# Static pad rows, overlapping last tiles and 28 extra products ahead of the expert tiles

## What was changed

The pad rows are now written once, early and at fixed places: the first 128 rows of each expert's part, and the end blocks as before, in two transfers in place of fifteen. GpSimd waits for both ahead of its first layer norm, since the scatters now overwrite what the pads have filled. An expert's last tile no longer reads past its end: its first row is moved back (at most to the start of the expert's part), so that it overlaps the tile before. The rows that are computed a second time get a mask on their row number, so that the output scatter leaves them out; TensorE spreads the overlap over the partitions by a small product, and VectorE forms the masked numbers tile by tile. Behind the count, TensorE does 28 products of 128x242 that nobody reads, into a bank that is then free. The declarations of the new tiles and semaphores are left out here.

```diff
...
@@ -228,14 +234,6 @@
 
             return 0 <= t - back < n
 
-
-        def write_pads(eng, experts):
-
-            eng.wait_ge(s_pads, 2)
-            eng.wait_ge(r_start, 1)
-            for e in experts:
-                first = eng.value_load(pad_row[0:1, e:e + 1], min_val=e * CAP, max_val=e * CAP + N)
-                eng.dma_start(region_d[bass.ds(first, 128), :], pads[:, :]).then_inc(d_pads, 16)
 
         block = ctx.enter_context(nc.Block())
 
@@ -263,14 +261,13 @@
                          W2.rearrange("e (c h) o -> h (e c) o", h=128)).then_inc(l_ffn, 16)
             sp.dma_start(b1_in[:, :], b1.rearrange("e (c h) -> (e c) h", h=128)).then_inc(l_ffn, 16)
             sp.wait_ge(s_pads, 2)
-            for n in range(XT):
-                sp.dma_start(region_d[E * CAP + n * 128:E * CAP + (n + 1) * 128, :], pads[:, :]).then_inc(d_extra, 16)
-
-            write_pads(sp, range(0, E // 2))
+            sp.dma_start(region_d[0:E * CAP, :].rearrange("(e r) c -> r e c", r=CAP)[0:128, :, :],
+                         pads[:, :].unsqueeze(1).to_broadcast([128, E, ROW])).then_inc(d_pads, 16)
+            sp.dma_start(region_d[E * CAP:E * CAP + XT * 128, :].rearrange("(n r) c -> r n c", r=128),
+                         pads[:, :].unsqueeze(1).to_broadcast([128, XT, ROW])).then_inc(d_pads, 16)
 
             sp.wait_ge(d_rows, 16 * B)
-            sp.wait_ge(d_pads, 16 * E)
-            sp.wait_ge(d_extra, 16 * XT)
+            sp.wait_ge(d_pads, 32)
             sp.wait_ge(r_row, 1)
             for s in range(NT):
                 u = s % RING
@@ -321,7 +318,10 @@
                                pattern=[[128 // EG, EG]], channel_multiplier=-1).then_inc(s_power, 1)
             pool.iota(col_iota[:, :], pattern=[[1, EF * EG]], base=1, channel_multiplier=0, **fl).then_inc(s_colio, 1)
             pool.iota(base_row[:, :, :], pattern=[[0, 4], [CAP, E]], base=0, channel_multiplier=0, **fl).then_inc(s_colio, 1)
+            pool.iota(part0[:, :], pattern=[[0, 1]], base=0, channel_multiplier=1, **fl).then_inc(s_colio, 1)
             pool.memset(seen[:, 0, :], 0.0).then_inc(s_colio, 1)
+            pool.iota(base_e[:, :], pattern=[[CAP, E]], base=0, channel_multiplier=0, **fl).then_inc(s_colio, 1)
+            pool.memset(lim[:, E:E + 1], float(E * CAP + XT * 128)).then_inc(s_colio, 1)
             pool.memset(pads[:, 0:2 * D], 0.0).then_inc(s_pads, 1)
             pool.iota(pads[:, 2 * D:ROW].bitcast(I32), pattern=[[0, 1]], base=NOROW, channel_multiplier=0).then_inc(s_pads, 1)
             pool.iota(rows[0:L, :, 2 * D:ROW].bitcast(I32).rearrange("p b a -> p (b a)"), pattern=[[L, B]], base=0,
@@ -374,6 +374,8 @@
                 pool.indirect_dma_start(region_d, bass.IndirectOffsetOnAxis(pos[0:L, b:b + 1], 0), rows[0:L, b, :], None,
                                         bounds_check=E * CAP - 1, oob_is_err=False).then_inc(d_rows, 16)
 
+            pool.wait_ge(s_rowid, 1)
+            pool.wait_ge(d_pads, 32)
             pool.wait_ge(l_rows, 16 * N_ROWS)
             norm1(0)
             norm1(1)
@@ -392,8 +394,9 @@
 
             for s in range(NT):
                 u = s % RING
+                pool.wait_ge(f_si, s + 1)
                 pool.wait_ge(f_y, s + 1)
-                pool.indirect_dma_start(out, bass.IndirectOffsetOnAxis(xg[:, u, 2 * D:ROW].bitcast(I32), 0), y_out[:, u, :], None,
+                pool.indirect_dma_start(out, bass.IndirectOffsetOnAxis(sidx[:, s:s + 1], 0), y_out[:, u, :], None,
                                         bounds_check=N - 1, oob_is_err=False).then_inc(f_sca[u], 16)
             for u in range(RING):
                 pool.wait_ge(f_sca[u], 16 * len(range(u, NT, RING)))
@@ -496,8 +499,6 @@
 
             act.wait_ge(f_b1, 1)
             act.activation(b1T[:, :], psT[:, 0, 0:E * FC], ACT.Identity).then_inc(f_b1T, 1)
-
-            write_pads(act, range(E // 2, E))
 
             act.wait_ge(r_eid, 1)
             act.wait_ge(f_b1T, 1)
@@ -795,12 +796,20 @@
                 link(ins, r_chain, rl)
 
             dve.wait_ge(r_cnt, 1)
-            dve.tensor_copy(pad_row[0:1, :], psU[0:1, E:2 * E]).then_inc(r_start, 1)
             ne, tiles, skip = (cnt[0:1, n, :] for n in range(3))
-            rlink(dve.tensor_copy(ne, psU[0:1, 0:E]))
-            rlink(dve.tensor_tensor(cmpt[0:1, :, :], ne.unsqueeze(2).to_broadcast([1, E, B - 1]),
-                                    tile_starts[0:1, :].unsqueeze(1).to_broadcast([1, E, B - 1]), ALU.is_gt))
-            rlink(dve.tensor_reduce(tiles, cmpt[0:1, :, :], AX.X, ALU.add))
+            dve.tensor_copy(ne, psU[0:1, 0:E]).then_inc(r_chain, 1)
+            rl[0] += 1
+            dve.tensor_scalar(dlim[0:1, 0, :], psU[0:1, 0:E], -128.0, 0.0, ALU.add, ALU.max).then_inc(r_chain, 1)
+            rl[0] += 1
+            dve.wait_ge(r_chain, 1)
+            dve.tensor_tensor(cmpt[0:1, :, :], ne.unsqueeze(2).to_broadcast([1, E, B - 1]),
+                              tile_starts[0:1, :].unsqueeze(1).to_broadcast([1, E, B - 1]), ALU.is_gt).then_inc(r_chain, 1)
+            rl[0] += 1
+            dve.wait_ge(r_chain, 2)
+            rlink(dve.tensor_tensor(lim[0:1, 0:E], dlim[0:1, 0, :], base_e[0:1, :], ALU.add))
+            dve.tensor_reduce(tiles, cmpt[0:1, :, :], AX.X, ALU.add).then_inc(r_chain, 1)
+            rl[0] += 1
+            rlink(dve.tensor_tensor(dlim[0:1, 1, :], lim[0:1, 1:E + 1], lim[0:1, 0:E], ALU.subtract))
             dve.tensor_scalar(skip, tiles, -128.0, float(CAP), ALU.mult, ALU.add).then_inc(r_chain, 1)
             rl[0] += 1
             rlink(dve.tensor_tensor_scan(tscan[0:1, :], ones_e[0:1, :], tiles, 0.0, ALU.mult, ALU.add))
@@ -808,10 +817,23 @@
                                     tile_iota[0:1, :].unsqueeze(2).to_broadcast([1, NT, E]), ALU.is_le))
             dve.tensor_reduce(tab[0:1, 0, :], past[0:1, 0, :, :], AX.X, ALU.add).then_inc(r_chain, 1)
             rl[0] += 1
-            rlink(dve.tensor_tensor(past[0:1, 1, :, :], past[0:1, 0, :, :], skip.unsqueeze(1).to_broadcast([1, NT, E]), ALU.mult))
+            dve.tensor_tensor(past[0:1, 1, :, :], past[0:1, 0, :, :], skip.unsqueeze(1).to_broadcast([1, NT, E]),
+                              ALU.mult).then_inc(r_chain, 1)
+            rl[0] += 1
+            dve.wait_ge(r_chain, rl[0] - 1)
             dve.tensor_scalar(eid[0:1, :], tab[0:1, 0, :], float(E - 1), None, ALU.min).then_inc(r_eid, 1)
-            rlink(dve.tensor_reduce(tab[0:1, 1, :], past[0:1, 1, :, :], AX.X, ALU.add))
-            dve.tensor_tensor(row0[0:1, :], tab[0:1, 1, :], tile_rows[0:1, :], ALU.add).then_inc(r_row, 1)
+            dve.tensor_tensor(past[0:1, 2, :, :], past[0:1, 0, :, :], dlim[0:1, 1, :].unsqueeze(1).to_broadcast([1, NT, E]),
+                              ALU.mult).then_inc(r_chain, 1)
+            rl[0] += 1
+            dve.wait_ge(r_chain, rl[0])
+            rlink(dve.tensor_reduce(tab[0:1, 1:3, :], past[0:1, 1:3, :, :], AX.X, ALU.add))
+            rlink(dve.tensor_tensor(tab[0:1, 3, :], tab[0:1, 1, :], tile_rows[0:1, :], ALU.add))
+            dve.scalar_tensor_tensor(out=row0[0:1, :], in0=tab[0:1, 2, :], scalar=lim[0:1, 0:1], in1=tab[0:1, 3, :],
+                                     op0=ALU.add, op1=ALU.min).then_inc(r_row, 1)
+            dve.wait_ge(r_row, 1)
+            dve.tensor_tensor(again[0:1, :], tab[0:1, 3, :], row0[0:1, :], ALU.subtract).then_inc(r_again, 1)
+            dve.wait_ge(r_mask, 1)
+            rlink(dve.tensor_scalar(mask[:, :], psO[:, 0:NT], part0[:, 0:1], float(NOROW), ALU.is_gt, ALU.mult))
 
             dve.wait_ge(l_ffn, 48)
             dve.wait_ge(f_b1T, 1)
@@ -836,6 +858,7 @@
                                             b1T[:, bass.ds(e * FC + c, 1)], 0.0, ALU.add, ALU.max)
                 ins.then_inc(f_hV, 1)
                 dve.wait_ge(f_ld[u], 16 * (s // RING + 1))
+                dve.tensor_tensor(sidx[:, s:s + 1], xg[:, u, 2 * D:ROW].bitcast(I32), mask[:, s:s + 1], ALU.bitwise_or).then_inc(f_si, 1)
                 dve.tensor_tensor(resid[:, u, :], xg[:, u, 0:D], b2_bc[:, bass.ds(e * D, D)], ALU.add).then_inc(f_rs, 1)
                 if s > 0:
                     finish_rows(s - 1)
@@ -960,7 +983,7 @@
             rank_at = {b0 + nb + 10: g for g, (b0, nb) in enumerate(GROUPS)}
 
             pe.wait_ge(l_rows, 16 * N_ROWS)
-            pe.wait_ge(s_colio, 3)
+            pe.wait_ge(s_colio, 6)
             for t in range(STEPS):
                 p, par, even = t // 2, t // 2 % 2, t % 2 == 0
                 if has(t, 0):
@@ -1029,9 +1052,10 @@
 
             pe.wait_ge(r_seen, NG)
             pe.wait_ge(s_h1, B)
-            pe.matmul(psU[0:1, 0:E], ones_bf[0:L, 0:1], seen[0:L, NG, :], start=True, stop=True)
-            pe.matmul(psU[0:1, E:2 * E], ones_bf[0:L, 0:1], seen[0:L, NG, :], start=True, stop=False)
-            pe.matmul(psU[0:1, E:2 * E], ones_bf[0:1, 0:1], base_row[0:1, 0, :], start=False, stop=True).then_inc(r_cnt, 1)
```

(27 more changed lines are left out.)

## The program it belongs to

```python
h = _L0_tok_ref(x, W, b, gamma, beta)                  # (32, 121, 128)
h = h + _L0_attn_ref(_layernorm(h), edge_index, ...)   # 8 heads of 16, softmax over 121 keys
h = h + _L0_ffn_ref(_layernorm(h), Wr, br, W1, b1, W2, b2)

def _L0_ffn_ref(x, Wr, br, W1, b1, W2, b2):            # E = 8 experts, TOP_K = 1
    xf = x.reshape(-1, d)                              # 3872 rows of 128
    topk_logits, topk_idx = jax.lax.top_k(xf @ Wr + br, 1)
    topk_gates = jax.nn.softmax(topk_logits, axis=1)   # one entry: 1.0
    for e in range(E):
        h = jax.nn.relu(xf @ W1[e] + b1[e])            # 128 -> 512
        oe = h @ W2[e] + b2[e]                         # 512 -> 128
        out = out + jnp.where((topk_idx == e), topk_gates * oe, 0.0)
```

## Where the time went without the edit

| what | us |
|---|---|
| median of three runs | 352.64 (348.5 to 356.53) |
| the profiled execution's own time | 345.34 |
| its span in the profile | 343.6 |
| TensorE busy | 275.7 (80%) |
| VectorE busy | 225.4 (66%) |
| ScalarE busy | 227.0 (66%) |
| GpSimd busy | 213.2 (62%) |

### One profiled run, no edit

The page is one execution under the profiler, slowest core; times in us unless marked ns, Lnnn a source line. Parts: engine busy times, 40 slices in busy tenths (PEclk is TensorE's granted clock), DMA queues, the critical chain, the costliest instruction groups (busy, mean ns, idle before and its releaser), DMA issues. The chain is left out here.

```text
span 343.6 us, 7885 instructions
## 1 busy us (share of the span) xinstructions
PE 275.7 (80%) x2139; PEld 215.0 (63%) x2139; DVE 225.4 (66%) x714; ACT 227.0 (66%) x843; POOL 213.2 (62%) x299
## 2 busy tenths in 40 slices
PE   3890969899999998897898879856008999999980
PEld 2660746556767665665656656545007999999970
DVE  2895676888988999877787686455403565656540
ACT  3851378889888998697897788640005777777740
POOL 7044554787766867888888886667721454545551
PEclk9995698999999999999999999895557999999996
DMA  3200990000000000001000100112634333333300
GB/s 94 79 2 1 303 281 18 0 2 1 3 0 2 1 3 15 16 15 32 15 24 23 31 15 17 30 31 73 171 98 122 93 101 109 94 104 108 91 13 0
DMA packets 15579, 19.15 MB, mean 56 GB/s; under 512 B 3960, under 2 KB 11676, under 8 KB 15537
## 3 DMA queue, kind: packets, MB, share of 16 engines
q1 hardware_dynamic: 11520, 11.73, 12.1%
q0 software_dynamic: 3296, 5.98, 6.0%
q10 hardware_dynamic: 720, 0.94, 0.9%
HBM read 10.69 MB, written 8.44 MB: 56 GB/s over the span
## 5 line engine op out<-in xcount | busy, mean ns | idle before, releaser
L467 ACT ACTIVATE P<-psS,nmax 121x121 f32<-121x121 f32 x256 | 88.9, 380 | 17.9 <-DVE nmax L709 17.2
L929 PE MATMUL psS<-patT,qT 128*121 128x484 f32 x128 | 64.3, 607 | 2.5 <-ACT P L467 1.7
L396 POOL DMA_INDIRECT out<-y_out,xg x38 | 36.9, 971 | 46.9 <-issue 31.5
L362 POOL TENSOR_TENSOR P<-P,rden 121x968 f32<-121x968 f32 x31 | 56.5, 1823 | 8.2 <-DVE rden L781 7.6
L467 ACT ACTIVATION_READ_ACCUMULATOR P<-psS,nmax 121x1 f32 x256 | 57.4, 224 | 0.0
L835 DVE TENSOR_SCALAR hT<-psT,b1T 128x128 f32<-128x128 f32 x76 | 23.3, 347 | 46.7 <-PE psT L1062 46.6
L709 DVE TENSOR_REDUCE nmax<-psS 121x4 f32<-121x484 f32 x64 | 41.5, 651 | 15.0 <-PE psS L929 15.0
L941 PE MATMUL psT<-ident,P 121*121 121x121 f32 x256 | 34.4, 277 | 15.2 <-POOL P L362 13.2
L941 PEld LDWEIGHTS psT<-ident,P 121*121 121x121 f32 x256 | 29.7, 185 | 21.9 <-POOL P L362 19.2
L374 POOL DMA_INDIRECT region_d<-rows,pos x32 | 34.9, 1091 | 8.8 <-issue 8.8
L476 ACT ACTIVATE PT<-psT 121x968 f32<-121x968 f32 x32 | 32.0, 1000 | 12.6 <-PE psT L941 12.6
(11 more groups left out here) (210 smaller groups left out, 620.4 us busy)
## 6 DMA issues: line engine op xcount, KB each, us to landing
xg<-region_d SPq DMA_DIRECT2D x38, 128.5 KB
W_sb<-in_L_ffn_W SPq DMA_DIRECT2D x1, 2048.0 KB, 9.2
region_d<-pads SPq DMA_DIRECT2D x11, 128.5 KB, 4.3
out<-y_out,xg POOLq DMA_INDIRECT x38
region_d<-pads ACTq DMA_DIRECT2D x4, 128.5 KB
b_bc<-in_L_ffn_b SPq DMA_DIRECT2D x1, 512.0 KB, 5.9
region_d<-rows,pos POOLq DMA_INDIRECT x32
xs<-in_x ACTq DMA_DIRECT2D x1, 402.5 KB, 3.9
```

The costliest lines, as they stand in the source:

```text
L362: pool.tensor_tensor(P[0:L, i % 2, :, :], P[0:L, i % 2, :, :], rden[0:L, i % 2, :].unsqueeze(2).to_broadcast([L, H, L]), ALU.mult).then_in ...
L396: pool.indirect_dma_start(out, bass.IndirectOffsetOnAxis(xg[:, u, 2 * D:ROW].bitcast(I32), 0), y_out[:, u, :], None, bounds_check=N - 1, o ...
L467: ins = act.activation(P[0:L, t % 2, h, :], psS[0:L, h // HG, h % HG * L:(h % HG + 1) * L], ACT.Exp, bias=nmax[0:L, h:h + 1], accum_out=de ...
L929: pe.matmul(psS[0:L, g, 0:HG * L], qT[:, t // 2 % 2, g, t % 2 * L:t % 2 * L + L], kbd[:, t % 4, g, :], start=True, stop=True).then_inc(s_S, 1)
```

## Forecast, written ahead of the run

The prediction took the kernel to be bound by waits, not arithmetic, where the change acts: 352.6 + 24.5 (delayed first norm) - 3 (hand-over gains) = 374 us, 8 times in 10 between 367 and 381.

## Timing with the edit

The changed kernel took 375.39 us, the median of 371.16 to 377.13, where the kernel before, run beside it, took 350.57 us (348.16 to 356.53). The profiled execution took 377.13 us, and its span is 375.2 us. It is the slowest of the four, while the profiled execution of the kernel before (345.34 us) was quicker than all four beside it: the two spans differ by 31.6 us, the medians by 24.8 us.

The account below looks back on a forecast made before the run.

Parts of the forecast that it names:

- The main cause: Ahead of the first layer norm: GpSimd's new wait for both pad writes delays attention by 24.5 us, all on the path.
- The size of the delay: First layer norm: starts near 57 us instead of 32.5, after pad writes reached at 46.40 us and 3.6 us of added traffic.
- strongest way to the other side: Early wait: pad writes overtake the weights, land before the norm is due; 349 us. Chance of within 2%: 0.03.
- The hand-over: Before the expert tile loads: taking the pad writes out gains about 2 us; row scatters still hold loads until about 254.
- The 28 products: TensorE at the hand-over: may keep its clock up; counted 1 of roughly 2 us, since they end before the first tile.
- The masks: Expert tile loop: small VectorE work in the slack of a PE-bound loop.
- The sum: Whole kernel: 352.6 + 24.5 - 3 = 374 us.
- the base that was taken: Whole kernel: 352.6 us, the starting time to which the delay and gains were applied.
- the gain of 3 us: Hand-over to the expert tiles: about 2 us from the pad writes and 1 us from the products.

## Review

### Why the prediction was right, and where a step of it missed

**The main cause: a wait for writes that are issued late stands ahead of attention.** The prediction said that GpSimd's wait for the pad writes, put ahead of the first layer norm, would hold up attention by 24.5 us. In the trace GpSimd stood idle for 24.64 us ahead of that norm, which began at 60.89 us; the second pad write had landed at 60.74 us. Three changes of one thing each show that this is the loss. With the wait moved to the first scatter, and all else of the change kept, the kernel took 349.2 us against 350.6 us before. With the wait left in place and the pad writes issued ahead of the weight loads it took 349.3 us. And the kernel before with nothing but such a wait added took 375.4 us in one execution, with its norm begun 22.5 us later and the pad write named as what ended the wait; in that execution the tiles also took 5.5 us longer than before, which the wait does not explain.

**The size of the delay: right, with its two ends shifted.** The prediction took the norm from 32.5 to 57 us; in the profiled execution the gap ran from 36.25 to 60.89 us. Both ends moved together, since the start-up was 3.9 us slower there at a lower TensorE clock, and the sync engine issues the weights only when GpSimd's own gather, the instruction just ahead of the wait, has landed: the gather came 3.9 us later, and the first weight load at 37.61 us where it was at 33.65. The step held: from the first pad write's issue to the norm the prediction had 10.6 us (46.4 to 57), and the trace has 10.3 us. Most of the wait is not the landing of the pads. Of the 24.6 us, 14.3 passed before the first pad write was even issued, at 50.57 us: 1.4 until the gather had landed, the rest while the sync engine was handing over the weights and the biases. The other 10.3 us passed from then on.

The Trainium skill says, on its page "DMA: Bandwidth & Descriptors" in the section "Queues, rings and completion order", that each DMA engine consumes a queue's descriptors in ring order. The trace agrees: the 16 KB load of the expert biases, issued behind the weights, took 15.3 us to land (11.4 us of them its own issue), and the two pad writes behind it landed after its 54.4 us, at 58.4 and 60.7 us. So the pad writes did not overtake the weights, which was the prediction's strongest way to the other side.

**The hand-over: right in kind, 1.5 us and not 2.** The prediction expected about 2 us from taking the pad writes out of the wait ahead of the tile loads. From the count to the first tile's transpose it was 18.15 us before, 16.61 us in the changed kernel, and 16.50 to 16.66 us in the variants of it. The last row scatter is issued 10.5 us after the count in both. Before, the last pad write landed 4.70 us after that issue; now the scatter itself, the last thing waited for, lands 2.84 us after it, close to the 3 us that the prediction had. So 1.86 us were won there, and 0.3 us were given back between that landing and the first transpose, 3.25 us where it was 2.94 us.

**The 28 products: this step missed.** The prediction counted 1 us for warmer first tiles, and the traces show no such gain. The products do bring the clock to full, and in the profiled execution of the changed kernel the first tile is done at 0.46 and 0.55 us for four matmuls. But between the products' end and 291 us TensorE did 0.55 us of work in 3.5 us, waiting for the tiles; the granted clock fell to half (1.2 GHz) at 292 us, and the second tile's matmuls took 0.85 us. In two more kernels with the same products the first tile was not even warm throughout: with the wait moved to the first scatter its two groups of four took 0.85 us each, and with the pad writes issued ahead of the weights 0.49 and 0.86 us. The reason for which the prediction halved this term, that the products end ahead of the first tile, held; but no gain at all is left. From the first transpose to TensorE's last matmul it was 75.04 us in the kernel before and 75.23 us in the changed one; with the products left out it was 75.90 us. Apart from the one execution with its unexplained 5.5 us in the tiles, no run shows more than 0.9 us for them, and by as much the kernel before and the one with the products left out, neither of which has any, differ. The Trainium skill's page "TensorE: Matmul & The Clock Gate", in its section "What's actually happening", says that the throttled state is the default and activity releases it; the trace agrees, with 0.50 of full speed at the beginning of the products and 1.00 from 279 us on, 5.5 us into the 14.1 us that they took.

**The masks: right, no cost.** VectorE's extra operation takes 0.15 us per tile, and a tile still comes every 1.9 us, as before.

**The sum.** It gave 374 us; the kernel took 375.4 us. That the two are so close is in part luck: the base that was taken, 352.6 us, was 2.0 us above the 350.6 us of the runs beside the changed kernel, the gain of 3 us was 1.5 us too large, and the two errors nearly cancel. On the measured terms, 350.6 + 24.6 - 1.5 is 373.7 us; the 1.7 us left is less than the 6 us over which the changed kernel's own runs spread. In the profiled execution attention, from the first transpose of normalized rows to the count, was 4.4 us longer than in that of before. Over the six profiled executions the length of this stage goes with the clock that was granted in it: 205.8 and 206.7 us at 0.95, 207.9 at 0.94, 208.5 and 210.2 at 0.93, and 212.0 at 0.92. The code is the same there, but the two at 0.95 are the kernel before, as it was and with a wait added, and the four below it have the rest of the change; why the clock differed was not settled.

### What to carry to other kernels

A wait that guards a buffer belongs directly ahead of the first instruction that overwrites the buffer, not at the head of the engine's program: here the same wait cost 24.6 us ahead of the first norm and nothing ahead of the first scatter. Before adding a wait on a transfer, look up when its queue issues it: behind 4 MB of weights, which themselves wait for a gather, it was issued at 50.6 us, ahead of both at 10.8 us. Extra products that raise TensorE's clock in a wait won nothing here that the runs show: they ended 2.4 us ahead of the first tile, and the second tile, in other executions the first already, ran at half clock all the same.

### What the runs showed of the hardware that was not expected

The start-up, up to 31 us, runs the same instructions on TensorE in all these kernels, yet its clock there differed from one profiled execution to another. The stretch from 9 to 22 us (length, TensorE's busy us and instructions, granted clock, DMA share, GB/s), before:

```profile
9.00:22.00 13.00, 11.54 (x57) 1.00 0.16 51
```

and after:

```profile
9.00:22.00 13.00, 11.84 (x42) 0.75 0.16 50
```

Three of the six profiled executions had 1.00 there, and their first norm could begin at 32.3 to 32.5 us; three had 0.74 or 0.75, and there it was 36.2 to 36.4 us. So 3.9 us of any difference between two single profiles of this kernel may be the clock of the start-up alone. The three with 1.00 are the kernels without the 28 products, and the three others those with them; the products come some 240 us later in the program, and one execution of each does not tell a cost of theirs from a coincidence.

The sync engine was held for 11.4 us by the issue of a load of 16 KB, while the 4 MB ahead of it were under way: behind the large transfers on the same queue not only that small one was late, but all that its engine issued after it. The two loads of 2 MB ahead of it had taken 0.39 and 0.81 us to issue.
